# Walking the edges four rows at a time, through a ring of 32 slots

## The diff under test

A step becomes a turn: one quad of four edge rows for one node tile. The four products of a turn are summed in one PSUM bank, and DVE adds once a turn to `acc`. There are 196 quads and at most 196 + 48 = 244 turns; a quad that holds edges of several tiles gets one turn for each of them, and its slots are read again. Each of the 784 rows is gathered once, into a ring of eight quads (32 slots). For every turn, tables computed on the chip give the place in `acc`, the slot of its quad and the number of quads that must have landed, and for every quad the count of turns after which its slots are free; DVE, PE and POOL load them into registers, eight at a time. POOL counts a quad as landed before it issues the one two further on. Stage A has two turns a tile, now and then one (90 for 48 tiles), the context six, stage B three a tile, with `mix_out` of a tile moved into the next tile. The dummy products (`follow`) are one a turn before stage B and none in it. The expert bias fold begins at tile 10 of stage B and takes half an expert a tile. Buffers are laid out anew; `load_ub(1)` waits for `b1_mm`, and `load_ub(2)` and `load_ub(3)` for the end of the walk.

```diff
-STEPS_J = 7
-STEP_BLOCK = 8
-S_GROUP = 4
+QUAD = 4
+QUADS = EROWS // QUAD
+RING = 8
+IN_FLIGHT = 2
+DEPTH = 4
+REGS = 8
 X_AHEAD = 8
 LN_BUFS = 3
 LN_UNITS = (NT + 1) // 2
 
-BLOCKS = (EFULL + 1 + (NT - 1) + STEP_BLOCK - 1) // STEP_BLOCK
+TURNS = QUADS + NT - 1
...
-        taken = {"a": 0, "b": 0, "c": 0}
         LATE = EXPERTS * HC * D // 2
+        RING_AT = 6 * D
+        RING_END = RING_AT + RING * QW_RING
+        taken = {"a": 0, "t": NT * KVW, "b": RING_END, "c": LATE}
 
...
-            for step in range(STEP_BLOCK * BLOCKS):
-                half, k = step // STEP_BLOCK % 2, step % STEP_BLOCK
-                if k % S_GROUP == 0:
-                    until(pool, s["p_ready"], step - 2 * STEP_BLOCK + S_GROUP)
-                    stand_alone(pool, s["waits_passed"])
-                pool.indirect_dma_start(out=G_half[half][:, k, 0:D], out_offset=None, in_=z_d[:, :],
-                                        in_offset=bass.IndirectOffsetOnAxis(ap=srcT[:, step:step + 1], axis=0)
-                                        ).then_inc(g_in[half][k // S_GROUP], 16)
+
+            def landed(q):
+
+                pool.wait_ge(g_in[q % IN_FLIGHT], 16 * QUAD * (q // IN_FLIGHT + 1))
+                pool.sem_inc(s["quads_in"], 1)
+            for q in range(QUADS):
+                if q >= RING:
+                    if q % REGS == 0:
+                        _, frees = nc.values_load_multi_w_load_instructions(
+                            rows_i[0:1, free_at + q:free_at + q + REGS], engines=[mybir.EngineType.Pool], min_val=1, max_val=TURNS,
+                            skip_runtime_bounds_check_because="a count of turns, and the first turn is of the first quad")
+                    pool.wait_ge(s["p_ready"], frees[q % REGS] & COUNT)
+                if q >= IN_FLIGHT:
+                    landed(q - IN_FLIGHT)
+                for k in range(QUAD):
+                    row = QUAD * q + k
+                    pool.indirect_dma_start(out=ring_rows[:, row % (RING * QUAD), 0:D], out_offset=None, in_=z_d[:, :],
+                                            in_offset=bass.IndirectOffsetOnAxis(ap=srcT[:, row:row + 1], axis=0)
+                                            ).then_inc(g_in[q % IN_FLIGHT], 16)
+            for q in range(QUADS - IN_FLIGHT, QUADS):
+                landed(q)
...
             def step_counts():
...
+                quads_i = quads_flat.bitcast(I32)
+                first, last = quads_flat[:, 0:NT], quads_flat[:, NT:2 * NT]
+                dve.tensor_copy(Lr, bank[6][:, 0:NT])
+                dve.tensor_copy(quads_i[:, 0:NT], bank[6][:, 0:NT])
+                L.after(dve.tensor_scalar(quads_i[:, NT:2 * NT], bank[7][:, 0:NT], float(QUAD - 1), None, ALU.add))
+                dve.tensor_tensor(has, bank[7][:, 0:NT], Lr, ALU.is_gt).then_inc(s["tables_ready"], 1)
+                L.after(dve.tensor_scalar(quads_i, quads_i, 2, None, ALU.logical_shift_right))
+                L.after(dve.tensor_copy(quads_flat, quads_i))
+                L.after(dve.tensor_tensor(turns_of, last, first, ALU.subtract))
+                L.after(dve.tensor_tensor(turns_of, turns_of, has, ALU.mult))
+                L.after(dve.tensor_tensor_scan(cend, ones49, turns_of, 0.0, ALU.mult, ALU.add))
+                L.after(dve.tensor_tensor(shift, first, cend, ALU.subtract))
+                L.after(dve.tensor_tensor(shift, shift, turns_of, ALU.add))
+                L.after(dve.tensor_tensor(delta[:, 0:NT - 1], shift[:, 1:NT], shift[:, 0:NT - 1], ALU.subtract))
...
+                L.after(dve.tensor_tensor(qcol, qcol, svals, ALU.add))
+                L.after(dve.tensor_scalar(qcol, qcol, float(QUADS - 1), None, ALU.min))
+                dve.tensor_scalar(qcol_i, qcol, float(QUADS), None, ALU.add).then_inc(s["qcol_ready"], 1)
+                dve.tensor_copy(slot_i, qcol)
+                dve.tensor_scalar(d128, tcol, float(P), None, ALU.mult)
+
+            def step_columns():
+
+                first = quads_flat[:, 0:NT]
+                dve.wait_ge(s["qcol_ready"], 1)
+                dve.tensor_scalar(cols[:, 0:2], tcol, float(PAYW), None, ALU.mult)
+                dve.tensor_scalar(cols[:, 4:6], qcol, 1.0, None, ALU.add)
+                dve.tensor_scalar(freed, svals, 1.0 - RING, None, ALU.add)
+                L.after(dve.tensor_scalar(slot_i, slot_i, RING - 1, None, ALU.bitwise_and))
+                dve.tensor_scalar(cols[:, 2:4], slot_i, float(QW_RING), None, ALU.mult)
+                for c in range(2):
+                    L.after(dve.tensor_scalar(gap, first, -1.0, freed[:, c:c + 1], ALU.mult, ALU.add))
+                    L.after(dve.scalar_tensor_tensor(out=gap, in0=gap, scalar=0.0, in1=turns_of, op0=ALU.max, op1=ALU.min))
...
+            def turn(j):
+
+                if j % REGS == 0:
+                    _, loaded = nc.values_load_multi_w_load_instructions(
+                        rows_i[0:1, place_at + j:place_at + j + REGS], engines=[mybir.EngineType.DVE], min_val=0, max_val=NT * PAYW,
+                        skip_runtime_bounds_check_because="a count of at most NT tiles, times the width of one")
+                    places.update({j + k: v for k, v in enumerate(loaded)})
+                dve.wait_ge(s["p_ready"], j + 1)
+                until(dve, s["acc_done"], j)
+                to = acc_flat[:, ds(places[j], ACCW)]
+                dve.tensor_tensor(to, to, bank[j % DEPTH][:, 0:ACCW], ALU.add).then_inc(s["acc_done"], 1)
+                if j + DEPTH < TURNS:
+                    build_S(j + DEPTH)
+            for j in range(DEPTH):
+                build_S(j)
...
+            for i in range(NT - 1):
+                mine = turns_of_a(i)
+                turn(mine[0])
                 if i in late:
-                    hk[3] = late[i]
-                return hk
-            blocks(lambda i, h, turn: walk(i, h, a_hooks(i)), 0, NT - 1)
+                    late[i]()
+                for j in mine[1:]:
+                    turn(j)
+                kmax_tile(i)
             kmax_tile(NT - 1, TAIL)
             dve.memset(kv_all[:, :, 2 * HID:KVW], 1.0)
...
-            blocks(lambda i, h, turn: walk(i, h, {0: lambda: sub_k(i - A2)}), A2, A2 + 6)
+            for g in range(6):
+                sub_k(g)
+                turn(CTX_FIRST + g)
             sub_k(6, 1, TAIL)
 
...
+            for t in range(NT):
+                mine = turns_of_b(t)
+                f = t - FOLD_AT
+                turn(mine[0])
+                b_q1(t)
+                turn(mine[1])
+                b_q2(t)
+                if t:
+                    b_o1(t - 1)
+                turn(mine[2])
+                if SPLIT_AT < t <= SPLIT_END:
+                    split_w2(t - SPLIT_AT - 1)
+                if t:
+                    b_o2(t - 1)
...
+            turn(TURNS - 1)
+            dve.wait_ge(s["bu_ready"], NT - 1)
+            b_o1(NT - 1)
+            b_o2(NT - 1)
+            dve.wait_ge(s["acc_done"], TURNS)
...
+            bases, needs = {}, {}
+
+            def turn(j):
+
+                if j % REGS == 0:
+                    _, loaded = nc.values_load_multi_w_load_instructions(
+                        rows_i[0:1, base_at + j:base_at + j + REGS], engines=[mybir.EngineType.PE], min_val=0, max_val=(RING - 1) * QW_RING,
+                        skip_runtime_bounds_check_because="a slot of the ring, times the width of one")
+                    bases.update({j + k: v for k, v in enumerate(loaded)})
+                    _, loaded = nc.values_load_multi_w_load_instructions(
+                        rows_i[0:1, need_at + j:need_at + j + REGS], engines=[mybir.EngineType.PE], min_val=1, max_val=QUADS,
+                        skip_runtime_bounds_check_because="a quad's number plus one")
+                    needs.update({j + k: v for k, v in enumerate(loaded)})
+                pe.wait_ge(s["quads_in"], needs[j] & COUNT)
+                pe.wait_ge(s["s_built"], j + 1)
+                until(pe, s["acc_done"], j + 1 - DEPTH)
+                for k in range(QUAD):
+                    rows = ring[:, k * ACCW:(RING - 1) * QW_RING + (k + 1) * ACCW]
+                    m = pe.matmul(bank[j % DEPTH][:, 0:ACCW], S_of[j % DEPTH][:, k, :], rows[:, ds(bases[j], ACCW)],
+                                  start=(k == 0), stop=(k == QUAD - 1))
+                m.then_inc(s["p_ready"], 1)
+                if j < B_FIRST:
+                    follow()
...
+            for i in range(NT - 1):
+                mine = turns_of_a(i)
+                turn(mine[0])
+                turn_a(i + 1)
+                for j in mine[1:]:
+                    turn(j)
+                kv(i)
...
+            for g in range(6):
+                turn(CTX_FIRST + g)
+                ctx_mm(g)
             ctx_mm(6, 1, TAIL, True)
...
+            for t in range(NT):
+                mine = turns_of_b(t)
+                f = t - FOLD_AT
+                if f == 0:
+                    pe.wait_ge(s["w1_in"], 16 * EXPERTS)
+                qu(t)
```

(198 more changed lines are left out.)

188 lines of the change are left out of this document (62 added, 126 removed).

## The computation

```python
xn = layernorm(x)
neigh_sum = segment_sum(xn[src], dst, num_segments=6250)        # the walk over the edges
deg = segment_sum(1, dst)
out = relu(concat([xn, neigh_sum / max(deg, 1)]) @ W + b)
gnn = out / max(norm(out), 1e-12)
# linear attention over all nodes: k softmax over nodes, q softmax over head dim
mix = rmsnorm((context(k, v) @ q) @ w_out + b_out) + xn
x = x + gnn + mix
x = x + moe_top2_of_8(layernorm(x))                              # experts 256 -> 1024 -> 256
```

## Baseline

| what | us |
|---|---|
| time, median of 3 (2065.57 to 2066.70) | 2065.89 |
| span of the profiled execution | 2267.2 |
| busy PE / weight load / DVE / ACT / POOL | 1666.7 / 1326.2 / 1305.5 / 899.5 / 1177.1 |
| first and last start of a gather in the walk | 90.5 / 1346.2 |

### Its profile

How to read it: one execution, slowest core, us unless ns; L and a number is a source line. 1 busy time by engine, 2 the same in 40 slices (tenths; PEclk the granted TensorE clock), 3 DMA queues, 4 the chain that set the end, 5 groups by cost and what they waited for, 6 DMA issues and landing times. The chain is left out here.

```text
span 2267.2 us, 34877 instructions
## 1 busy us (share of the span) xinstructions
PE 1666.7 (74%) x9448; PEld 1326.2 (58%) x9449; DVE 1305.5 (58%) x3579; ACT 899.5 (40%) x1840; POOL 1177.1 (52%) x1203
## 2 busy tenths in 40 slices
PE   6656566665756666787666663555999999999997
PEld 5534343443434434434444342443999999999996
DVE  6434343443434557776777667753666666666663
ACT  6501010110110233333444336642666666666663
POOL 3466666666656666666666543663333333333333
PEclk9867777776768877889787885557999999999998
DMA  7433333333333465656666536745565565555554
GB/s 203 122 111 106 100 104 100 103 105 96 103 95 91 149 222 178 195 180 190 184 206 191 181 110 199 257 167 156 122 137 129 128 136 128 133 130 134 132 126 93
DMA packets 193411, 325.02 MB, mean 143 GB/s; under 512 B 34453, under 2 KB 136865, under 8 KB 192286
## 3 DMA queue, kind: packets, MB, share of 16 engines
q0 software_dynamic: 80912, 208.73, 35.0%
q1 hardware_dynamic: 103574, 112.56, 16.2%
q10 hardware_dynamic: 8824, 2.61, 0.6%
HBM read 244.30 MB, written 80.26 MB: 143 GB/s over the span
## 5 line engine op out<-in xcount | busy, mean ns | idle before, releaser
L1245 DVE TENSOR_TENSOR acc_lent<-acc_lent,bank 128x258 f32 x832 | 350.0, 421 | 527.5 <-remote 267.6
L677 POOL DMA_INDIRECT G<-z_d,edge_tabs_lent x416 | 404.3, 972 | 294.2 <-issue 119.6
L677 POOL DMA_INDIRECT w2s_lent<-z_d,edge_tabs_lent x416 | 402.0, 966 | 182.3 <-issue 117.8
L1684 PE MATMUL bank<-G,S_lent 128*128 128x258 f32 x832 | 286.0, 468 | 156.3 <-DVE acc_lent L1245 86.2
L1684 PE MATMUL bank<-w2s_lent 128*128 128x258 f32 x832 | 293.6, 478 | 114.7 <-issue 71.9
L1684 PEld LDWEIGHTS bank<-G,S_lent 128*128 128x128 f32 x832 | 166.8, 226 | 240.6 <-issue 167.7
L1684 PEld LDWEIGHTS bank<-w2s_lent 128*128 128x128 f32 x832 | 171.9, 233 | 203.0 <-issue 139.0
L717 POOL DMA_INDIRECT out_dram<-G,acc_lent x112 | 178.3, 1592 | 201.3 <-DVE G L1572 126.3
L1551 DVE TENSOR_TENSOR acc<-w1s,acc 128x512 fp32r<-128x512 f32 x224 | 155.0, 693 | 204.7 <-ACT acc L995 182.5
L1008 ACT ACTIVATE G<-bank,acc_lent 128x256 f32<-128x256 f32 x448 | 188.0, 471 | 195.6 <-DVE acc L1592 84.7
L1888 PE MATMUL bank<-w2s,acc 128*128 x896 | 261.5, 292 | 1.8 <-DMA edge_tabs<-w2lo_d 1.8
(11 more groups left out here) (294 smaller groups left out, 3134.6 us busy)
## 6 DMA issues: line engine op xcount, KB each, us to landing
S<-w2lo_d POOLq DMA_DIRECT2D x56, 512.0 KB
edge_tabs<-w2lo_d POOLq DMA_DIRECT2D x56, 512.0 KB
acc_lent<-bucket_d SPq DMA_DIRECT2D x56, 266.0 KB, 2.9
bu_d<-w2s_lent SPq DMA_DIRECT2D x98, 128.0 KB
w2s_lent<-bu_d SPq DMA_DIRECT2D x12, 768.0 KB
w1s<-in_L_ffn_W_dram SPq DMA_DIRECT2D x8, 1024.0 KB
w2s_lent<-in_L_ffn_W_dram SPq DMA_DIRECT2D x32, 256.0 KB
w2hi_d<-w2s_lent SPq DMA_DIRECT2D x32, 256.0 KB
```

The source lines that it names most:

```text
L677: pool.indirect_dma_start(out=G_half[half][:, k, 0:D], out_offset=None, in_=z_d[:, :], in_offset=bass.IndirectOffsetOnAxis(ap=srcT[:, step ...
L1245: dve.tensor_tensor(to, to, bank[k % 4][:, 0:ACCW], ALU.add).then_inc(s["acc_done"], 1)
L1684: pe.matmul(bank[k % 4][:, 0:ACCW], S_half[half][:, k // S_GROUP, k % S_GROUP, :], G_half[half][:, k, :], start=True, stop=True).then_inc( ...
```

## Timing with the edit

New time over old: 0.978, so faster.

The kernel after takes 2019.55 us (2017.19 to 2020.03) against 2065.73 us: a ratio of 0.978 with a 95% interval of 0.976 to 0.980, 46 us or 2.2% faster.

A forecast was written before the change was run, and what follows sets the result against it. The walk was taken as bound by POOL's gathers, with stalls between them. 988 + 60 + 50 us gave about 1100 against 1257 in the profile; about 140 us off 2066, plus 4, gave 1930 us (1865 to 2005).

The forecast's parts named there:

- the price of the 48 gathers: Edge walk, POOL: leaving out 48 gathers at 1.26 us each, issue included, removes 60 us.
- waits to be removed: Edge walk, POOL: 239 us idle waiting for slots, much of it removed by 32 slots and 244 adds for 832.
- The timed run is shorter than the profiled one by a tenth: Whole kernel: the walk's saving in the profile, 1257 to about 1100 us, becomes about 140 us off the timed 2066.
- the forecast's sum: Edge walk in the profile: 988 us of gathers, 60 of loads and landing waits, 50 of stalls, about 1100 us.
- 60 us for register loads and landing waits, and 50 us of stalls: Edge walk after the change: time added to the 988 us of the 784 gathers.
- 4 us for the late loads after the walk: Behind the walk: loads that now come late add 4 us to the timed run.
- Stage A shrinks most, from 11.7 us a tile to about 9: Stage A of the walk: time a tile falls from 11.7 us to about 9, the largest reduction of any stage.
- POOL still leads, narrowly, in stage B: Stage B of the walk: POOL needs 11.4 us a tile, PE about 10 and DVE about 7.5.
- The way to the other side: Stage B: clock falls from 0.84, PE takes 16 to 17 us a tile, ending near 2120 us; chance of slower 0.08.

## Afterwards

### Why the forecast was wrong in size

The forecast was 1930 us (1865 to 2005), faster; measured were 2019.55 us, faster by 46 us and not by about 136. The direction was right, and the price of the 48 gathers, the first term, was close; the second, waits to be removed, hardly existed in the executions that ran like the timed ones.

**The cause of the measured gain is 48 gathers fewer.** The edge walk is bound by POOL's issue of indirect gathers. In a second trace of the kernel before, one that ran like the timed executions (2060.9 us; the clean trace below), 832 gathers of 0.981 us with 0.30 us between them took 1080.4 us, and only 15 us of waits were left. With just 48 of those gathers left out, and the counts that PE waits for lowered to match, the kernel before took 2020.46 us, the time of the kernel after within 1 us.

- *The gathers take 0.97 us and 0.29 us of issue each; 48 fewer are worth 60 us.* The price held: 48 x (0.981 + 0.300) = 61.5 us. But the walk, from the first gather to the end of the last, shrank by 44.0 us, as 17.5 came back: a gather took 0.989 us in place of 0.981 (784 x 0.0077 = 6.0 us), and the waits beyond 0.30 us grew from 14.7 to 26.2 us (11.5).
- *239 us of POOL's idle time are waits for slots, and the ring and the fewer adds should remove much of them.* **This step failed.** Of the 239 us, 26 were one wait ahead of the first gather, outside the walk: gathers, pauses and waits, as the forecast adds them, come to 1282 us and not to the 1257 of that walk. The others belonged to one profiled execution that was 201 us longer than the timed ones. In the clean trace POOL waits 27 us for slots, mostly in steps of the fixed 0.30 us, so there was next to nothing for a longer ring, a third of the adds or a new order to take away.
- *The timed run is shorter than the profiled one by a tenth, so the saving is scaled by a tenth.* This failed with it. The shortfall was not spread evenly: 176 of the 206 us between the two traces lay in the walk, all of it in those waits, and 28 us behind the walk. The walk of the kernel after, 1036 us, even came out below the 1100 of the forecast's sum; it was the walk before that was mis-sized, 1080 us in the clean trace and not 1257. It could have been seen ahead: 2066 us less 920 behind the last gather and 90.5 before the first leave 1055 us for the walk, and 832 x 1.26 us are 1048.
- *60 us for register loads and landing waits, and 50 us of stalls.* Too much: all idle time of POOL in the walk beyond the fixed 0.30 us was 26 us. *4 us for the late loads after the walk*: what follows the last gather takes 892.7 us after and 892.5 before.
- *Stage A shrinks most, from 11.7 us a tile to about 9.* Its length after came out, 8.9 us a tile (the 90th add begins at 514 us), but from 10.3 in the clean trace of the kernel before (the 384th at 584). The gathers did not get faster by it: from 300 to 500 us both kernels issue 157. Stage A now holds fewer of the gathers, and stage B more.
- *POOL still leads, narrowly, in stage B.* It leads: it waited 4.9 us for PE in the whole walk.
- *The way to the other side, a clock that falls without the dummy products,* did not come: from 700 to 900 and from 900 to 1100 us, in stage B, the granted clock was 0.91 and 0.86, against 0.92 and 0.85 in the clean trace of the kernel before.

What the rest of the change does is real, but hidden. With about half of the gathers left out of each kernel (424 and 408 stay, and POOL waits for slots for long in both), the old order took 1830 us and the new one 1789 us; what the ring, the fewer adds and the order each give of this was not separated. And it isn't all superfluous. When the new kernel was given further adds that nothing reads, 586 of them, ten adds a tile in stage B, the time rose by 44 us to 2063, and the gain was gone: the walk took 8 us more, and what follows the last gather 31 us more. When each tile was given eight adds, as many as the kernel before has, the gathers still took 1030 us, but DVE's last add came 27 us behind the last gather in place of 8, and the time rose by 21 us to 2041. So the fewer adds keep the new order from trailing behind; they don't add to what the gathers give, since the old order with 832 adds and 784 gathers is as fast.

A rival reading is a link between DVE and POOL, by which fewer adds would make each gather shorter. The traces don't show it for these adds: DVE's busy time in the walk fell from 689 to 474 us, and a gather took 0.981 us before and 0.989 us after; with eight adds a tile put back into the new kernel it took 774.1 / 784 = 0.987 us. By the Trainium skill (SBUF — State Buffer, "SBUF: two separate sides"), a DVE operation in a two-port mode locks GpSimd out of a shared port, and descriptors for the DMAs that it issues aren't written meanwhile. The same page of the Trainium skill ("Who interferes with whom") states that `tensor_tensor`, the operation of these adds, has no two-port mode; the gathers' times agree with that.

### What to carry to other kernels

Set the profiled span against the timed median before reading waits from a trace: where the span is longer, subtract the other stages from the timed run, see what it leaves for each wait, and treat the waits as the first thing that may not be there. Where a queue of indirect DMAs issues without a break, count DMAs: the time follows their number, and work saved on the engines that wait for them is hidden until the queue stops leading. A change that keeps the leader busy can still lose at the end of the stage, if another engine trails behind it when the leader is done.

### What was unexpected of the hardware

The time of a gather on POOL hardly moves with what else runs: 0.946 us is its median in both kernels and 0.95 in either stage, with 0.30 us to the next, though the DMA share went from 0.41 in stage A to about 0.7 in stage B. (The mean moves a little: in the kernel after 0.97 us from 300 to 500 us and 1.01 from 900 to 1100.) The next gather does not wait for the data: in the clean trace of the kernel before, the slice of a group's fourth gather ends at 302.96 us and the next slice begins at 303.26, but the products that wait for that group begin at 304.72. By the Trainium skill (Perfetto Trace Analysis, "DMA Instruction — SWDGE (GPSIMD)") such a slice ends when the descriptors have been generated, not when the data has landed; the trace agrees, with those 1.76 us between the slice's end and the products.

The granted clock of TensorE was higher where the gathers held PE up less. From 140 to 300 us, in stage A, it was 0.84 in the clean trace of the kernel before and 0.85 in the kernel after, with PE 67% busy in both; in the kernel before with half its gathers, PE 86% busy, it was 1.00 there, and 0.94 over its walk in place of 0.87. Busy time alone doesn't tell it here: in the kernel before with 48 gathers fewer it was 0.99 from 900 to 1000 us, with PE 65% busy.

The kernel after has a pause of 2.0 to 3.6 us on POOL after every 112 gathers (six of them, 14 us together beyond the usual 0.30); the clean trace of the kernel before has none at that spacing. One of them, in POOL's timeline of the kernel after:

```profile
231.43 0.95 POOL L686 DMA_INDIRECT w2s_lent<-z_d,edge_tabs_lent  x1 [0.30 <-issue]
234.95 0.94 POOL L686 DMA_INDIRECT w2s_lent<-z_d,edge_tabs_lent  x1 [2.58 <-issue]
```

The profile names no releaser, and pauses stood ahead of the same six gathers when further adds were put into the kernel after, in both ways. They are 14 of the 26 us that POOL idled in the walk beyond 0.30 us a gather, and so more than the 11.5 us by which that idle time grew with the change; what they are stays open.
